# An adjacency-weighted mixer and a routed expert FFN on 8 cores: second expert layer in three float32r passes, batch norm folded into W1, group 0 in halves

**Profile.** The page is one execution under the profiler, slowest core; times in us unless marked ns, Lnnn a source line. Parts: engine busy times, 40 slices in busy tenths (PEclk is TensorE's granted clock), DMA queues, the critical chain, the costliest instruction groups (busy, mean ns, idle before and its releaser), DMA issues.

```text
span 131.6 us, 1823 instructions; the slowest of 8 cores (130.8 to 131.6 us)
## 1 busy us (share of the span) xinstructions
PE 125.8 (96%) x534; PEld 65.4 (50%) x534; DVE 83.7 (64%) x285; ACT 82.2 (62%) x184; POOL 27.1 (21%) x33
## 2 busy tenths in 40 slices
PE   5999997999999999999999999999999999999990
PEld 2655962774763444354457444464454454444530
DVE  1868999998999696959719250389666340173242
ACT  3118775483657899497858794556692852875430
POOL 3035690034011253520150300011300000300030
DMA  4999400000000000000002000000010000020002
GB/s 105 192 303 315 183 7 0 0 0 0 0 0 0 5 2 0 0 0 0 0 0 80 0 5 0 0 0 2 0 77 2 2 0 5 0 80 0 0 0 80
DMA packets 2041, 4.76 MB, mean 36 GB/s; under 512 B 232, under 2 KB 488, under 8 KB 2032
## 3 DMA queue, kind: packets, MB, share of 16 engines
q1 hardware_dynamic: 2016, 4.64, 11.6%
q10 hardware_dynamic: 16, 0.02, 0.0%
HBM read 3.61 MB, written 1.05 MB: 35 GB/s over the span
## 4 chain that ended last, share of the span: by engine, by line
PE 82%; DVE 12%; issue 2%; ACT 1%; POOL 1%; DVEq 0%
PE Y L489 21%; PE Z L480 21%; PE Z L466 6%; PE Z L470 5%; PE Z L467 5%; PE Y L361 4%; PE F L392 2%; PE F L409 2%; PE F L404 2%; PE F L445 1%; PE F L416 1%; DVE stat_a L604 1%; ACT scores L514 1%; PE F L440 1%; PE F L434 1%
## 5 line engine op out<-in xcount | busy, mean ns | idle before, releaser
L480 PE MATMUL Z<-h,e 128*128 128x512 f32 x64 | 32.6, 595 | 0.0
L489 PE MATMUL Y<-h,eo 128*128 128x512 f32 x64 | 31.7, 598 | 0.0
L595 ACT ACTIVATE h_relu<-Z,t_col,s_col 128x512 f32<-128x512 f32 x32 | 24.3, 772 | 7.8 <-PE Z L480 6.5
L588 ACT ACTIVATE h<-Z,t_col,s1u_col 128x512 f32<-128x512 f32 x32 | 24.2, 772 | 6.7 <-PE Z L470 6.7
L809 DVE TENSOR_TENSOR h<-h_relu,route 128x512 f32<-128x512 f32 x32 | 21.1, 688 | 9.7 <-ACT h_relu L595 6.5
L480 PEld LDWEIGHTS Z<-h,e 128*128 128x128 f32 x64 | 11.8, 190 | 8.6 <-issue 6.2
L489 PEld LDWEIGHTS Y<-h,eo 128*128 128x128 f32 x64 | 11.4, 190 | 9.1 <-issue 6.5
L361 PE MATMUL Y<-steady 128*128 128x512 bf16 x39 | 11.4, 439 | 1.5 <-DVE steady L792 1.5
L852 POOL TENSOR_TENSOR residual<-residual,y_bias 128x512 f32<-128x512 f32 x4 | 5.1, 1266 | 36.0 <-ACT residual L550 36.0
L466 PE MATMUL Z<-x_hi,e_hi 128*128 128x512 f16 x32 | 12.2, 382 | 0.0
L467 PE MATMUL Z<-x_hi,e_lo 128*128 128x512 f16 x32 | 12.1, 379 | 0.0
(11 more groups left out here) (161 smaller groups left out, 186.0 us busy)
## 6 DMA issues: line engine op xcount, KB each, us to landing
tok_in<-in_tok_dram SPq DMA_DIRECT2D x3, 384.0 KB, 9.8
out_dram<-out_sb SPq DMA_DIRECT2D x4, 256.0 KB, 2.0
e1t<-in_e1t_dram SPq DMA_DIRECT2D x1, 512.0 KB, 8.1
e<-in_e_dram SPq DMA_DIRECT2D x1, 512.0 KB, 9.3
eo<-in_eo_dram SPq DMA_DIRECT2D x1, 512.0 KB, 10.4
packed<-in_pack_dram SPq DMA_DIRECT2D x1, 265.0 KB, 5.3
tok_in<-in_tok_dram SPq DMA_DIRECT2D x1, 256.0 KB, 3.1
packed<-in_pack_dram SPq DMA_DIRECT2D x1, 168.5 KB, 2.9
```

The source lines that it names most:

```text
L480: pe.matmul(Z2[:, i % 2, :], e2[:, e, :], h1[d][:, :], start=True, stop=True).then_inc(s.z2_done, 1)
L489: pe.matmul(Y[:, :], eo[:, e, :], h2[d][:, :], start=(e == 0), stop=(e == NE - 1)).then_inc(s.y_done, 1)
L588: act.activation(h1[d][:, :], Z1[:, i % 2, :], ACT.Relu, bias=t_col[:, 0, e:e + 1], scale=s1u_col[:, e:e + 1]).then_inc(s.h1_ready, 1)
L595: act.activation(h2_relu[i % RELU_DEPTH][:, :], Z2[:, i % 2, :], ACT.Relu, bias=t_col[:, 1, e:e + 1], scale=s_col[:, 1, e:e + 1]).then_inc ...
```

**Old kernel.**

| | before |
|---|---|
| time, median of 3 runs | 133.41 us (133.31 to 133.73) |
| the profiled execution: its time, span of its slowest core | 133.44 us, 131.6 us |
| spans of the cores | 130.8 to 131.6 us |
| mean granted TensorE clock of the cores | 0.999 to 1.000 |
| PE busy | 125.8 us (96%), 534 matmul records |
| DVE busy | 83.7 us (64%) |
| ACT busy | 82.2 us (62%) |
| POOL busy | 27.1 us (21%) |
| loads and stores | 4.76 MB |

**Computes.**

```python
# x (8, 2048, 128), adj (8, 2048, 2048), all float32; blocks are the 64x64 diagonal blocks of adj
x = x + gnn(layernorm(x), adj)
x = x + ffn(layernorm(x))

def gnn(h, adj):
    Whc = (h @ W).reshape(B, C, 64, 128)
    e = leaky(Whc @ a, 0.2)
    scores = softmax(blocks * e[..., None], axis=-1)
    out = einsum('bcij,bcjf->bcif', scores, Whc)
    y = leaky(out @ W1 + b1, 0.01); y = leaky(y @ W2 + b2, 0.01); y = y @ W3 + b3
    return layernorm(y + out) * ln_g + ln_b

def ffn(x):                       # E = 8 experts, D = H = 128; bn is a batch norm at inference
    w = softmax(mean(x, axis=0) @ Wr + br)          # one weight per position and expert
    h = relu(bn1(einsum('bfd,edh->bfeh', x, W1) + b1))
    h = relu(bn2(einsum('bfeh,ehk->bfek', h, W2) + b2))
    y = einsum('bfeh,ehd->bfed', h, Wo) + bo
    return einsum('bfed,fe->bfd', y, w)
```

**Modification.**

- L2 takes three float32r passes: e2_hi x h1_hi, e2_lo x h1_hi, e2_hi x h1_lo. ScalarE rounds `h1` to float32r, and VectorE computes the rest (`h1_lo`) from the same PSUM bank. L1 of step i waits for `h1_lo` of step i-2. W2 is split once, by ScalarE and GpSimd.
- L1 keeps its three passes, with float32r halves for f16 ones. The scale of the first batch norm is multiplied into W1, and its shift goes into W1 through an offset, with `x_hi` and `x_lo` made of x + 1; `h1` is then a bare Relu.
- x is also loaded in turned form (`xt`, 256 KB a group), for the dot product with `a`; the turns by TensorE, their copies by ScalarE and group 3's dot product by VectorE go away.
- Group 0 goes through the mixer in two halves (parts 0 and 1; groups 1 to 3 are parts 2 to 4).
- The two leaky steps of the MLP are one ScalarE Prelu each, where they were a ScalarE linear and a VectorE operation.
- The router works 128 wide: its weights are spread over the experts by one VectorE multiply with a mask, and `route` is one matmul with ones where there were eight. `rw_turn` turns 128x128. b3 and bo come with `pack`, and b3 is split in two float32r parts.
- All four orders are new: two groups (0 and 1) stand ahead of the first expert step. Warm matmuls are 34 where there were 39.

```diff
+PARTS = ((0, 0, 2), (0, 2, 4), (1, 0, 4), (2, 0, 4), (3, 0, 4))
+X1N_ON_DVE = (0, 1)
...
         def _(sp):
             sp.dma_start(packed[:, 0:PACK_FIRST], pack[:, 0:PACK_FIRST]).then_inc(s.w_landed, 16)
+            sp.dma_start(xt[0][:, :], xt_in[0]).then_inc(s.xt0_landed, 16)
             sp.dma_start(tok_in[0][:, 0:GB * P], tok[0][:, 0:GB * P]).then_inc(s.x0_landed, 16)
...
+            sp.dma_start(xt[1][:, :], xt_in[1]).then_inc(s.xt1_landed, 16)
             sp.dma_start(tok_in[1][:, :], tok[1]).then_inc(s.tok1_landed, 16)
             sp.dma_start(flat(e1t), e1t_in).then_inc(s.e1_landed, 16)
             sp.dma_start(flat(e2), e2_in).then_inc(s.e2_landed, 16)
...
                 if name == "L1":
...
                     if i >= 2:
-                        pe.wait_ge(s.h1_ready, i - 1)
+                        pe.wait_ge(s.h1_lo_ready, i - 1)
                     pe.matmul(Z1[:, i % 2, :], e1_hi[:, e, :], x_hi[g % 2][:, :], start=True, stop=False)
                     pe.matmul(Z1[:, i % 2, :], e1_lo[:, e, :], x_hi[g % 2][:, :], start=False, stop=False)
...
                 if name == "L2":
...
                     pe.wait_ge(s.h1_ready, i + 1)
-                    pe.matmul(Z2[:, i % 2, :], e2[:, e, :], h1[d][:, :], start=True, stop=True).then_inc(s.z2_done, 1)
+                    pe.matmul(Z2[:, i % 2, :], e2_hi[:, e, :], h1_hi[d][:, :], start=True, stop=False)
+                    pe.matmul(Z2[:, i % 2, :], e2_lo[:, e, :], h1_hi[d][:, :], start=False, stop=False)
+                    pe.wait_ge(s.h1_lo_ready, i + 1)
+                    pe.matmul(Z2[:, i % 2, :], e2_hi[:, e, :], h1_lo[d][:, :], start=False, stop=True).then_inc(s.z2_done, 1)
...
-                    for e in range(NE):
-                        mm = pe.matmul(bank("c", g)[:, e * C:(e + 1) * C], spread[:, e, :], rw16_t[g][:, :],
-                                       start=True, stop=True)
-                    mm.then_inc(s.route_done, 1)
+                    pe.matmul(bank("c", LAST[g])[:, :], ones16[:, :], flat(spread[g % 2]), start=True, stop=True).then_inc(s.route_done, 1)
...
+                    act.activation(mlp1[g % 2][:, cols], bank("a", i)[:, cols], ACT.Prelu, bias=b1_col, alpha=MLP_ALPHA
+                                   ).then_inc(s.mlp1_ready, 1)
...
-                    act.activation(h1[d][:, :], Z1[:, i % 2, :], ACT.Relu, bias=t_col[:, 0, e:e + 1],
-                                   scale=s1u_col[:, e:e + 1]).then_inc(s.h1_ready, 1)
+                    act.activation(h1_hi[d][:, :], Z1[:, i % 2, :], ACT.Relu).then_inc(s.h1_ready, 1)
...
+                if name == "e2_hi":
+                    act.wait_ge(s.e2_landed, 16)
+                    act.activation(half_of(e2_hi, i), half_of(e2, i), ACT.Copy).then_inc(s.e2_hi_ready, 1)
...
+                if name == "e1_sum":
+                    dve.wait_ge(s.e1_landed, 16)
+                    dve.tensor_reduce(sums1[:, :], e1t[:, :, :], AX, ALU.add).then_inc(s.e1_summed, 1)
...
+                if name == "h1_lo":
+                    d = i % DEPTH
+                    dve.wait_ge(s.h1_ready, i + 1)
+                    if i >= DEPTH:
+                        dve.wait_ge(s.z2_done, i - DEPTH + 1)
+                    dve.scalar_tensor_tensor(h1_lo[d][:, :], Z1[:, i % 2, :], 0.0, h1_hi[d][:, :].bitcast(F32), ALU.max,
+                                             ALU.subtract).then_inc(s.h1_lo_ready, 1)
...
+                    dve.tensor_tensor(spread[g % 2][:, :, :], rw_split[g][:, :].unsqueeze(2).broadcast_to([P, NE, C]),
+                                      mask[:, :].unsqueeze(1).broadcast_to([P, NE, C]), ALU.mult).then_inc(s.spread_ready, 1)
...
 PE_ORDER = order("""
...
+    warm.7 wprep fdot.0 fdot.1 warm.12 fdot.2 turn.0 warm.9 mix.0 turn.1 mix.1 mlp1.0 zmix.0 warm.3 mlp1.1 mlp2.0
+    mlp2.1 zmlp.0 zmix.1 turn.2 zmlp.1 e1_turn.0 mix.2 warm.3 mlp1.2 e1_turn.1 mlp2.2 zmix.2 zmlp.2 x_turn.0
+    x_turn.1 warm.3 L1.0 L1.1 router.0 L1.2 L1.3 L2.0 L2.1 L1.4 L1.5 L2.2 L2.3 rw_turn.0 L1.6 y_bias.0 L2.4
+    x1_turn.0 L2.5 route.0 L1.7 fdot.3 L3.0 L3.1 L3.2 x_turn.2 L2.6 L3.3 L2.7 L1.8 router.1 L1.9 turn.3 L3.4 mix.3
...
 DVE_ORDER = order("""
...
+    x1n.0 x1n.1 e1_lo.1 x_lo.0 x_lo.1 feat.0 feat.1 h1_lo.0 h1_lo.1 stats_z.2 h1_lo.2 logit.0 h1_lo.3 gain.2 h1_lo.4
+    rw.0 x1.2 h1_lo.5 stats_c.2 h2.0 h2.1 shift.2 h2.2 h1_lo.6 h1_lo.7 h2.3 weigh.3 x_lo.2 feat.2 probs.3 h2.4 pt.3
```

More of the change, by code:

```diff
@@ L9 @@
 F32 = mybir.dt.float32
+F32R = mybir.dt.float32r
 F16 = mybir.dt.float16
@@ L27 @@
 BN_EPS = 1e-3
-QUARTERS = 4
 PACK = {}
@@ L38, with parts_up_to @@
 PACK_FIRST = PACK["bn"].stop
-RANGE_1 = 2.0 ** -5
-BIAS_ON_PE = ()
+PARTS = ((0, 0, 2), (0, 2, 4), (1, 0, 4), (2, 0, 4), (3, 0, 4))
+X1N_ON_DVE = (0, 1)
+def parts_up_to(g):
+    return sum(part[0] <= g for part in PARTS)
 class Signals:
@@ L62, in __init__ @@
         self.ident_ready = new("ident_ready")
+        self.ident_zero = new("ident_zero")
+        self.consts_ready = new("consts_ready")
+        self.halves_zero = new("halves_zero")
+        self.halves_ready = new("halves_ready")
+        self.ones_ready = new("ones_ready")
+        self.steady_ready = new("steady_ready")
+        self.neg_ones_ready = new("neg_ones_ready")
+        self.mask_ready = new("mask_ready")
+        self.w_sum = new("w_sum")
+        self.w_mean = new("w_mean")
@@ L145, in __init__ @@
         self.rstd_c_done = new("rstd_c_done")
+        self.fdot_done = new("fdot_done")
+        self.factor_leaky = new("factor_leaky")
+        self.factor_ready = new("factor_ready")
+        self.weighed = new("weighed")
+        self.top_done = new("top_done")
+        self.exp_done = new("exp_done")
+        self.inv_total_done = new("inv_total_done")
+        self.share_ready = new("share_ready")
+        self.probs_ready = new("probs_ready")
+        self.probs_turned = new("probs_turned")
+        self.pt_ready = new("pt_ready")
+        self.mix_done = new("mix_done")
+        self.mix_ready = new("mix_ready")
+        self.mlp1_done = new("mlp1_done")
+        self.mlp1_ready = new("mlp1_ready")
+        self.mlp2_done = new("mlp2_done")
+        self.mlp2_ready = new("mlp2_ready")
+        self.b3_hi_ready = new("b3_hi_ready")
+        self.b3_ready = new("b3_ready")
+        self.z_done = new("z_done")
+        self.gained = new("gained")
+        self.xb_ready = new("xb_ready")
+        self.x1_ready = new("x1_ready")
+        self.shift_ready = new("shift_ready")
+        self.x1n_ready = new("x1n_ready")
+        self.x_turned = new("x_turned")
+        self.xt_ready = new("xt_ready")
+        self.x_lo_ready = new("x_lo_ready")
+        self.feat_half_ready = new("feat_half_ready")
+        self.feat_ready = new("feat_ready")
+        self.router_done = new("router_done")
         self.logit_ready = new("logit_ready")
+        self.neg_top_done = new("neg_top_done")
+        self.ex_done = new("ex_done")
         self.ex_inv_done = new("ex_inv_done")
         self.rw_ready = new("rw_ready")
+        self.rw_top_ready = new("rw_top_ready")
         self.rw_hi_ready = new("rw_hi_ready")
-        self.s_ready = new("s_ready")
-        self.iu1_ready = new("iu1_ready")
+        self.rw_split_ready = new("rw_split_ready")
+        self.spread_ready = new("spread_ready")
+        self.route_done = new("route_done")
+        self.route_ready = new("route_ready")
+        self.rw_turned = new("rw_turned")
+        self.rw_t_ready = new("rw_t_ready")
+        self.y_bias_done = new("y_bias_done")
+        self.y_bias_ready = new("y_bias_ready")
+        self.x1_turned = new("x1_turned")
+        self.x1t_ready = new("x1t_ready")
+        self.residual_ready = new("residual_ready")
         self.bn_var = new("bn_var")
@@ L154, in __init__, with build @@
         self.bn_rstd = new("bn_rstd")
+        self.s_ready = new("s_ready")
         self.t_step = new("t_step")
[L156 to L163, removed]
+        self.t_ready = new("t_ready")
+        self.e1_summed = new("e1_summed")
+        self.c_step = new("c_step")
+        self.e1_offset_ready = new("e1_offset_ready")
+        self.e1_scaled = new("e1_scaled")
+        self.e1_turned = new("e1_turned")
+        self.e1_hi_ready = new("e1_hi_ready")
+        self.e1_lo_ready = new("e1_lo_ready")
+        self.e2_hi_ready = new("e2_hi_ready")
+        self.e2_lo_ready = new("e2_lo_ready")
+        self.rw_zero = new("rw_zero")
+        self.z1_done = new("z1_done")
+        self.h1_ready = new("h1_ready")
+        self.h1_lo_ready = new("h1_lo_ready")
+        self.z2_done = new("z2_done")
+        self.h2_relu_ready = new("h2_relu_ready")
+        self.h2_ready = new("h2_ready")
+        self.y_done = new("y_done")
+def build(nc, tok, xt_in, pack, e1t_in, e2_in, eo_in, out):
     with ExitStack() as ctx:
@@ L270, in build @@
         F = [psum(f"F{i}", [P, N]) for i in range(3)]
[L272 to L276, removed]
-        FREE = {("c", 0): MLP2_READ[0], ("a", 3): (s.x1t_ready, 1), ("c", 3): MLP2_READ[3],
```

(166 more changed lines are left out.)

640 lines of the change are left out of this document (256 added, 384 removed).

**Predicted.** The prediction took TensorE to bound the kernel from the first expert step to the end. From 133.4 us it took 6.7 (second layer) and 3.5 (preparation), added 2 (waits), and forecast 125.2 us, range 121.0 to 130.0.

**Outcome.** The edit hardly moved the run time (-0.4%).

The changed kernel takes 132.95 us (median of 6 runs, 132.7 to 133.19). Its ratio to the kernel before is 0.996, with a 95% interval of 0.9947 to 0.9972: faster by 0.4%, some 0.5 us, where 8.2 us were forecast. In the profiled execution the slowest core's span is 130.8 us, where it was 131.6. (The changed kernel's written order holds 37 warm matmuls, 7, 12, 9, 3, 3 and 3, and not the 34 that the list of changes gives.)

What follows compares the result with a forecast made beforehand.

Steps and rivals of the forecast that it cites:

- 6.7 for the second layer: Second expert layer: three float32r passes take 0.65 us for 0.86, saving 0.21 us in each of 32 steps, 6.7 us.
- 3.5 for the preparation: Before the first expert step: fewer groups, turns, copies and leaky steps, against more loads and group 2's chain; 3.5 us net gain.
- 2 for waits: Expert steps: TensorE now and then waits for VectorE's low halves or the weighted h2, 2 us lost.
- The pass was taken as long as an f16 one: Expert layers: a float32r pass of 512 columns was assumed to cost 0.22 us, like the f16 one.
- less than 0.5 us: Router: its small matmuls were said to change by less than 0.5 us.
- The clock should hold: Expert steps: TensorE's clock was expected to hold, after a granted clock of 1.00 before the change.
- VectorE's subtraction: VectorE in the expert steps: 32 added subtractions at about 0.69 us each, 22 us.
- the rival with passes at half the f16 rate: Expert layers: six float32r passes per step cost 0.22 us more each, 42 us, kernel about 167 us; no separate chance.
- The milder rival: Expert steps: VectorE paces every step and the kernel ends near 134 us; no separate chance, slower in all 0.08.

**Why the prediction was wrong.**

The prediction said 125.2 us, from 133.4 less 6.7 for the second layer, less 3.5 for the preparation, plus 2 for waits. The kernel takes 132.95. **The main cause: the shorter passes save 3.4 us and not 6.7, and the mixer work moved among the expert steps and the waits for VectorE cost more than that.** From the first expert step to the last output add (the step stage) the kernel takes 94.1 us where it took 92.1. The first step starts 2.9 us earlier on the slowest core; 1.9 us more of that gain were lost because TensorE still ran at its lower clock level on half of the cores. Step by step:

- **The pass was taken as long as an f16 one; wrong, and the largest miss.** A float32r pass moves the chain by 0.233 us and an f16 one by 0.2155. That touches six passes a step, also the three of the first layer that were f16 before. The second layer gains 0.16 us a step (5.1 us) and the first loses 0.05 (1.7 us), so 3.4 us are left of the 6.7. With all halves in f16 the passes stood 0.216 us apart and the kernel took 131.07 us. With two of the six passes cut to 384 columns each of them shrank to 0.177 us under an unchanged weight load of 0.19 us: the column stream sets the pace. The Trainium skill, "TensorE: Matmul & The Clock Gate", section "Weight-path perf modes — Fast Weight Load (FWL) and DoubleRow", states that the fast weight load is on for 128 weights when the input type is not FP32. The trace agrees as far as loads go: 98 ns for f16, and 188 to 191 for float32r as well as for float32. The run with 384 columns shows that this isn't what costs the time here.

- **Waits for VectorE were put at 2 us; right in size, but the step stage has two limits and not one.** With VectorE relieved of 11.2 us of subtractions the stage fell by 1.7 us (the kernel took 131.51 us). With 3.4 us taken from TensorE by f16 passes it fell by 1.8 us, and with the second layer back in float32, 5.1 us more for TensorE, it rose by 2.6 us only. So about half of what TensorE saves is spent in waits. That what a full TensorE saves is gained may have held for the kernel before, and does not for this one, where VectorE is busy 77.9 of 94.1 us and sits between two layers of each step.

- **One of the waits is a collision.** On VectorE the weighting of h2, of median 0.68 us, took 1.78 us once and 1.53 us once, and on GpSimd the addition of the bias to the residual took 1.80 us once, where that takes 1.27. In the kernel before the two never went past 0.69 and 1.27 on the slowest core. VectorE and then GpSimd on the slowest core of the changed kernel:

```profile
61.45 1.53 DVE L815 TENSOR_TENSOR h<-h_relu,route 128x512 f32<-128x512 f32 x1
...
92.17 0.69 DVE L770 TENSOR_TENSOR spread<-rw_split,mask 128x512 f16<-128x512 f32 x1
...
92.78 1.78 DVE L815 TENSOR_TENSOR h<-h_relu,route 128x512 f32<-128x512 f32 x1
```

```profile
61.17 1.27 POOL L872 TENSOR_TENSOR residual<-residual,y_bias 128x512 f32<-128x512 f32 x1
...
92.22 1.80 POOL L872 TENSOR_TENSOR residual<-residual,y_bias 128x512 f32<-128x512 f32 x1
```

  TensorE sat idle 0.48 us for the weighting that took 1.78. The Trainium skill, "SBUF — State Buffer", section "SBUF: two separate sides", says that a VectorE operation with two SBUF inputs and a GpSimd operation that reads SBUF take one port pair in turn: the one that starts first keeps it for the whole instruction. The trace agrees. At 61 us GpSimd started first and kept its 1.27 us, and only VectorE was late. At 92 us a VectorE multiply of two SBUF tiles was running when GpSimd started, and first GpSimd and then the weighting were late. In both cases the weighting ended 0.54 us after the GpSimd addition. With VectorE relieved of subtractions the long weighting was still 1.77 us, but TensorE's recorded idle time in the step stage was 0.3 us in all. No run separated the collision, so its cost isn't shown by itself.

- **The preparation was put at 3.5 us net; it gave about 1.0.** The gross gain was larger: with TensorE at its upper level the first step starts at 31.6 us on the latest core, 4.8 us earlier than before, and VectorE has 23.7 us to do ahead of it where it had 29.2 (that this sets the start was not tested). But mixer work that stood ahead of the steps is now done by TensorE between them. The step stage is 2.1 us longer (94.18 for 92.08), though its passes are 3.4 us shorter and waits explain 1.7, so 3.8 us are left for it (2.1 + 3.4 - 1.7). A count from the two traces, each matmul at the usual distance of its kind to the next, bears this out as an estimate: the matmuls outside the three expert layers come to 13.4 us in the step stage before and to 17.6 after. Group 2's mixer and the dot products of groups 2 and 3 add 5.7 us there, and the smaller router matmuls give back 1.5 to 2. I had seen that the group moves and priced it too low, and "less than 0.5 us" for the router matmuls was too low as well.

- **"The clock should hold": wrong.** On four of eight cores the 12 warm matmuls near 8 us took 4.6 to 5.3 us and not 2.75: TensorE was still at its 1.2 GHz level, and the trace's clock record first shows 1.00 at 12.4 to 14.0 us there. A fifth core fell to that level in them and took 4.35, a sixth fell later. All eight cores have the same stretch ahead of these matmuls, a wait of 0.5 us or more and matmuls of one column; on the cores that came through it at the upper level the record begins at 5.0 to 5.6 us, or has no entry. What stands behind the slow matmuls came up to 2.7 us later, and since the time is that of the slowest core, one such core is enough. Before, TensorE turned x at that point, and the starts lay within 0.8 us. With 8 more warm matmuls in all, set into the gaps, all cores ran at the upper level from about 6 us on and the kernel took 131.07 us, 1.9 less. Moving only three of them forward gave no gain (133.87 us): on three cores the level had not risen, and on four it fell in a gap some 3 us later. The Trainium skill, "TensorE: Matmul & The Clock Gate", section "What's actually happening", states that the throttled state is the default and that activity releases it. The trace agrees: in the run with three matmuls moved forward the granted clock went from 1.00 to 0.50 on core 0 behind a stretch in which TensorE was busy 1.19 of 2.00 us.

Set against the prediction, from start to end on the slowest core: -4.8 (earlier start) + 1.9 (clock) - 3.4 (passes) + 3.8 (moved work) + 1.7 (waits) = -0.8 us, and the profiled spans fell by 0.8. This is no separate proof, as the 3.8 was found as what the other terms leave; the count of 17.6 - 13.4 = 4.2 us is the check on it, and it agrees to about half a microsecond.

What held: VectorE's subtraction takes 0.686 us (0.69 forecast, 22 us in all), and the rival with passes at half the f16 rate didn't come true. The milder rival, VectorE pacing every step at 134 us, came near in number and not in mechanism: 11.2 us less for VectorE gave only 1.7.

**What to carry to other kernels.**

Take the length of a pass from a row of the same number format; a pass only 8% longer (0.233 us for 0.2155) took half of the forecast gain here, as 192 of them run. When a change gives a second engine 20 us inside a loop whose first engine is full, test both limits: here each microsecond taken from TensorE gave about half of one. And where work is dropped from a start-up stretch, look at the durations of equal matmuls on every core: filling the gaps with eight matmuls of no use gave 1.9 us here, where the whole change had given 0.5.

**What the hardware showed that I had not expected.**

- A float32r pass of 512 columns stands 0.233 us from the next, one of 384 columns 0.177: 0.46 ns a column, against 0.42 for f16 (0.2155 us).
- The windows of the profile can say a granted clock of 1.00 from the start where matmul durations (0.44 us for 512 columns) show the lower level. The trace's clock record has no entry for the lower level at the start, only from the first rise on; it shows 0.50 for a level that was lost again, and after the last work.
- When the level rises differs from core to core and from run to run: in one execution of the same program the first clock entries lie between 5.0 and 14.0 us, and the first expert step starts between 30.8 and 33.5 us.
- A VectorE operation with two SBUF inputs that met a GpSimd addition was stretched from 0.68 to 1.53 and 1.78 us, and both times ended 0.54 us after the addition.
